# Final sums of a routed feed-forward kernel: fifteen read buffers, and whole tiles given to GpSimd or to VectorE

**Trace summary.** The page is one execution under the profiler, slowest core; times in us unless marked ns, Lnnn a source line. Parts: engine busy times, 40 slices in busy tenths (PEclk is TensorE's granted clock), DMA queues, the critical chain, the costliest instruction groups (busy, mean ns, idle before and its releaser), DMA issues.

```text
span 696.8 us, 13079 instructions
## 1 busy us (share of the span) xinstructions
PE 643.6 (92%) x3644; PEld 521.5 (75%) x3644; DVE 577.0 (83%) x933; ACT 396.3 (57%) x568; POOL 341.7 (49%) x434
## 2 busy tenths in 40 slices
PE   3799999999999988999979999999999999999881
PEld 2465656566666625999969999999999999999870
DVE  5478899999999876887588989989989889895793
ACT  4677788788887763112246566566565565664100
POOL 5467778787887540063213543442434435312534
PEclk9899999999999998999999999999999999999996
DMA  6463444443434520303669999999999999972776
GB/s 208 124 205 106 128 132 127 127 129 118 154 108 140 192 84 8 125 1 91 215 178 303 296 290 294 300 293 296 276 314 282 292 303 302 283 230 88 250 239 250
DMA packets 90846, 137.34 MB, mean 197 GB/s; under 512 B 11096, under 2 KB 51032, under 8 KB 90816
## 3 DMA queue, kind: packets, MB, share of 16 engines
q1 hardware_dynamic: 83456, 112.84, 52.4%
q0 software_dynamic: 7360, 24.12, 10.3%
HBM read 99.70 MB, written 20.97 MB: 173 GB/s over the span
## 4 chain that ended last, share of the span: by engine, by line
PE 50%; DVE 5%; DMA 3%; issue 2%; POOL 1%; SPq 1%; ACT 0%; POOLq 0%; DVEq 0%; ACTq 0%
PE ps_h L1404 11%; PE ps_h L1405 11%; PE ps_h L1406 10%; PE ps_y L1421 6%; PE ps_y L1422 6%; PE ps_y L1423 5%; DVE x L1324 1%; DMA w_f<-in_L_ffn_w_dram 1%; PE ps_y L1431 1%; DMA xt<-ys 1%; DMA x_rows<-xn,slots_in 1%; SPq L45 1%; DVE x_lo L1147 1%; POOL x_rows L1003 0%; DVE g_f L1160 0%
## 5 line engine op out<-in xcount | busy, mean ns | idle before, releaser
L1404 PE MATMUL ps_h<-x_hi,w_hi 128*128 128x256 f32 x744 | 210.5, 283 | 6.8 <-DVE x_lo L1147 6.7
L1405 PE MATMUL ps_h<-x_lo,w_hi 128*128 128x256 f32 x744 | 209.9, 282 | 0.0
L1406 PE MATMUL ps_h<-x_hi,w_lo 128*128 128x256 f32 x744 | 209.0, 281 | 0.0
L1404 PEld LDWEIGHTS ps_h<-x_hi,w_hi 128*128 128x128 f32 x744 | 134.3, 181 | 8.9 <-DVE x_lo L1147 7.5
L1405 PEld LDWEIGHTS ps_h<-x_lo,w_hi 128*128 128x128 f32 x744 | 134.0, 180 | 1.2
L1406 PEld LDWEIGHTS ps_h<-x_hi,w_lo 128*128 128x128 f32 x744 | 134.8, 181 | 0.0
L683 PE MATMUL ps_o<-probs,v_t 128*128 128x512 f32 x256 | 119.8, 592 | 0.0
L1013 POOL DMA_INDIRECT ys<-y_sb,slots_out x46 | 50.6, 1100 | 99.6 <-ACT y_sb L1089 85.5
L524 DVE TENSOR_REDUCE qmax<-ps_max 128x2 fp32r<-128x1024 f32 x64 | 78.3, 1224 | 16.0 <-PE ps_max L639 13.7
L86 DVE TENSOR_TENSOR w_lo<-w_f,w_hi 128x1408 fp32r<-128x1408 f32 x50 | 79.0, 1618 | 7.2 <-ACT w_hi L75 6.4
L1078 ACT ACTIVATE silu<-ps_h 128x256 f32<-128x256 f32 (+1 forms) x93 | 33.9, 373 | 78.0 <-PE ps_h L1406 77.3
(11 more groups left out here) (148 smaller groups left out, 1180.0 us busy)
## 6 DMA issues: line engine op xcount, KB each, us to landing
w_f<-in_L_ffn_w_dram SPq DMA_DIRECT2D x46, 704.0 KB
w_f<-in_L_ffn_w_dram SPq DMA_DIRECT2D x23, 512.0 KB, 4.7
xt<-x_rows SPq DMA_DIRECT2D x184, 64.0 KB, 5.8
xd<-in_x_dram SPq DMA_DIRECT2D x64, 128.0 KB, 2.6
kd<-in_ctx_dram SPq DMA_DIRECT2D x64, 128.0 KB, 2.6
xt<-ys SPq DMA_DIRECT2D x12, 512.0 KB, 5.3
w_f<-in_L_ffn_w_dram SPq DMA_DIRECT2D x23, 192.0 KB, 5.7
k_rows<-in_ctx_dram SPq DMA_DIRECT2D x64, 64.0 KB, 2.0
```

Of the source, the lines that this page charges most:

```text
L1404: nc.tensor.matmul(acc, hi[:, c, cols], x_hi[b][:, c, :], start=c == 0, stop=False)
L1405: nc.tensor.matmul(acc, hi[:, c, cols], x_lo[b][:, c, :], start=False, stop=False)
L1406: last = nc.tensor.matmul(acc, lo[:, c, cols], x_hi[b][:, c, :], start=False, stop=c == KC - 1)
```

**Old kernel.**

| | before |
|---|---|
| median of 3 runs | 698.32 us (697.02 to 700.04) |
| profiled execution: time, span | 698.72 us, 696.8 us |
| TensorE matmul busy | 643.6 us (92%) |
| VectorE busy | 577.0 us (83%) |
| ScalarE busy | 396.3 us (57%) |
| GpSimd busy | 341.7 us (49%) |
| HBM read, written | 99.70 MB, 20.97 MB |

**Computes.**

```
x = x + attention(layernorm(x), ctx)                  # x: 4 x 512 x 512, 2048 rows of 512
x = x + ffn(layernorm(x))
ffn: scores = sigmoid(xt @ gate_w.T)                  # 8 experts, the best 2 of each row, H = 352
     routed = sum over the two experts of combine * ((silu(xt @ w1[e]) * (xt @ w3[e])) @ w2[e])
     shared = (silu(xt @ sw1) * (xt @ sw3)) @ sw2
     return routed + shared
```

**Patch.** Nine more buffers are used for the reads: the float32 weights (three), and the high and low parts of the second set of weights (six), free by then. So 15 of the 16 tiles are read at once, as soon as ys is stored and the last weights have been split. GpSimd finishes tiles 0 to 4 alone: it adds one plane to x1, then the other. VectorE does the same for tiles 5 to 15, in two instructions for each tile, the second of which waits for the first. VectorE's places for sums stay, with other tiles: 5, 6, 7 and 8, 9 and 10, and 11 to 15, where 0 and 1, 2 and 3, 4 to 6, 7 to 9, and 10 to 15 were.

```diff
--- before.py
+++ after.py
@@ -784,9 +784,16 @@
     x_blocks = [xt[:, b, 0:2 * L].rearrange("p (j q f) -> p j q f", j=2, q=4) for b in range(2)]
     x_turned = [xt[:, 2 + b, 0:KC * GROUP].rearrange("p (c t) -> p c t", c=KC) for b in range(2)]
 
-    NZ = 6
+    def pair_of(tile):
+
+        return tile.rearrange("p c h -> p (c h)")[:, 0:2 * L].rearrange("p (j l) -> p j l", j=2)
+
     both = [xt[:, c, 0:2 * L].rearrange("p (j l) -> p j l", j=2) for c in range(4)]
     both += [x_rows[:, 2 * c:2 * c + 2, :] for c in range(2)]
+    both += [pair_of(f[:, :, :]) for f in weights["f"]]
+    both += [pair_of(half[1][part][:, :, :]).bitcast(F32) for half in (w_hi, w_lo) for part in range(3)]
+    NZ = len(both)
+    POOL_TILES, DVE_TILES = range(0, 5), range(5, NT)
 
     slots_in = [sb(f"slots_in{p}", [P, 2], U32) for p in range(2)]
     slots_out = [sb(f"slots_out{p}", [P, 2, 2], U32) for p in range(2)]
@@ -853,7 +860,7 @@
         upper_made weights_made parts_made place_made row_made spot_made entries_placed table_step src_made dst_made
         xhi_made xlo_made hu_ready silu_made gf_made ghi_made
         glo_made y_ready y_taken out_stored upper_hi_made upper_lo_made lower_hi_made lower_lo_made ins_made outs_made
-        turned w1_landed w3_landed w2_landed gather_passed sp_passed both_summed combined""".split()
+        turned w1_landed w3_landed w2_landed gather_passed sp_passed dve_plane pool_plane pool_combined dve_combined""".split()
     S = {n: sem(n) for n in names}
     x_landed = [sem(f"rows_landed{p}") for p in range(2)]
     blocks_landed = [sem(f"blocks_landed{p}") for p in range(2)]
@@ -938,10 +945,15 @@
 
         sp.wait_ge(y_stored[0], 32 * ((NX + 1) // 2))
         sp.wait_ge(y_stored[1], 32 * (NX // 2))
+        sp.wait_ge(S["upper_lo_made"], 2 * (NX + 1))
+        sp.wait_ge(S["lower_lo_made"], 2 * (NX + 1))
         for t in range(NZ):
             load_both(t)
         for t in range(NT):
-            sp.wait_ge(S["combined"], t + 1)
+            if t in POOL_TILES:
+                sp.wait_ge(S["pool_combined"], t + 1)
+            else:
+                sp.wait_ge(S["dve_combined"], t - DVE_TILES[0] + 1)
             if t + NZ < NT:
                 load_both(t + NZ)
             if t >= 2 * NA:
@@ -1036,10 +1048,12 @@
                 step(k * 2 + p, p, k)
         for s in range(NX - 5, NX):
             step(s, s % 2, s // 2)
-        for t in range(NT):
+        for n, t in enumerate(POOL_TILES):
             pool.wait_ge(both_landed[t % NZ], 16 * (t // NZ + 1))
-            nc.gpsimd.tensor_tensor(both[t % NZ][:, 0, :], both[t % NZ][:, 0, :], both[t % NZ][:, 1, :],
-                                    ALU.add).then_inc(S["both_summed"], 1)
+            nc.gpsimd.tensor_tensor(x1[:, t, :], x1[:, t, :], both[t % NZ][:, 0, :], ALU.add).then_inc(S["pool_plane"], 1)
+            pool.wait_ge(S["pool_plane"], n + 1)
+            nc.gpsimd.tensor_tensor(x1[:, t, :], x1[:, t, :], both[t % NZ][:, 1, :],
+                                    ALU.add).then_inc(S["pool_combined"], 1)
 
     def steps(eng, step):
 
@@ -1318,11 +1332,14 @@
         def combine(tiles):
 
             for t in tiles:
-                dve.wait_ge(S["both_summed"], t + 1)
+                n = t - DVE_TILES[0]
+                dve.wait_ge(both_landed[t % NZ], 16 * (t // NZ + 1))
                 if 2 * NA <= t < NT - 2:
                     dve.wait_ge(S["y_taken"], 2 * NX + t + 1)
-                nc.vector.tensor_tensor(x1[:, t, :], x1[:, t, :], both[t % NZ][:, 0, :],
-                                        ALU.add).then_inc(S["combined"], 1)
+                nc.vector.tensor_tensor(x1[:, t, :], x1[:, t, :], both[t % NZ][:, 0, :], ALU.add).then_inc(S["dve_plane"], 1)
+                dve.wait_ge(S["dve_plane"], n + 1)
+                nc.vector.tensor_tensor(x1[:, t, :], x1[:, t, :], both[t % NZ][:, 1, :],
+                                        ALU.add).then_inc(S["dve_combined"], 1)
 
         def at(s, G, ahead):
             return isinstance(s, int) and s == G - NA + ahead
@@ -1333,8 +1350,8 @@
                 upper_low(s + 3, 1 - p, 0)
                 upper_low(s + 3, 1 - p, 1)
             if at(s, LAST, 0):
-                combine(range(10, NT))
-                dve.wait_ge(S["combined"], NT)
+                combine(range(11, NT))
+                dve.wait_ge(S["dve_combined"], len(DVE_TILES))
             if not routed(s):
                 add_x1(s)
             if at(s, 1, 0):
@@ -1346,9 +1363,9 @@
             if at(s, 1, 0):
                 place_entries(4)
             if at(s, NA + NX, 0):
-                combine((0, 1))
+                combine((5,))
             if at(s, NA + NX, 1):
-                combine((4, 5, 6))
+                combine((7, 8))
             if at_least(s, -2) and at_most(s, NX - 3):
                 turn(s + 2, h + 1, p)
             if at_most(G, LAST - 2):
@@ -1369,9 +1386,9 @@
             if at(s, 1, 0):
                 place_entries(7)
             if at(s, NA + NX, 0):
-                combine((2, 3))
+                combine((6,))
             if at(s, NA + NX, 1):
-                combine((7, 8, 9))
+                combine((9, 10))
 
         nc.vector.memset(ones_b[:, :], 1.0).then_inc(S["consts_set"], 1)
         for s in range(-NA, 2 - NA):
```

**Estimate beforehand.** At the end each engine was taken to bind in turn, TensorE waiting for VectorE's x_lo, then VectorE waiting for GpSimd's sums. 4.3 us saved less 2.3 lost gives 2.0: 698.3 - 2.0 = 696.3 us, range 693.2 to 698.9 us.

**Outcome.** New time over old: 0.9972, so close to no change.

| | before | after |
|---|---|---|
| median, 20 executions each | 696.95 us | 695.83 us |
| profiled execution: time, span | 698.72, 696.8 us | 693.57, 691.7 us |
| VectorE busy | 577.0 us | 577.1 us |
| GpSimd busy | 341.7 us | 339.4 us |

The ratio after / before is 0.9972, 95% interval 0.9959 to 0.9985: about 2.0 us of 697 (0.28%) faster, clear of the noise and within half a per cent. It is the ratio of the means (697.48 and 695.52 us); the medians alone lie 1.1 us apart.

The account below looks back on a forecast made before the run.

Parts of the forecast that it names:

- VectorE's last stretch: From 670.72 us to the end: 18 adds without waiting and the hidden parts take about 14.6 us instead of 19.0, 4.3 saved.
- The loss ahead of x_lo: Before TensorE's last shared group: later reads, waiting for tile 5 and GpSimd overlap shift TensorE, 2.3 us lost.
- waiting for tile 5: Ahead of x_lo: VectorE, ready at 655.77 us, waits some 1.4 us for tile 5, estimated at about 657.2 us.
- overlap with GpSimd: Ahead of x_lo: GpSimd works without a gap until about 666 us, slowing VectorE's adds; costs 0.9 us more.
- The way to the slower side: Tile 5 comes at 660 us, hidden parts meet GpSimd adds, TensorE loses 8 us: 702.3 us; chance of slower 0.12.

**Why the sum came out right while two of its terms did not.**

**The main cause.** The kernel is 2.0 us faster (ratio 0.9972) because GpSimd no longer works to the end: what VectorE's last stretch wins (4.2 us in the traces) had been lost before it (4.1 us), and the 2.8 us behind VectorE's last additions are what is left. The kernel before made its last GpSimd sum at 689.0 us, and the instruction DRAIN that closes GpSimd's program needed 7.6 us from there; the last store had landed 3.2 us before it was over. After the change GpSimd's last sum ends 28 us before the last store has landed, and the span ends 0.6 us behind that store instead of 3.4 us: the 2.8 us. With one memset of 0.10 us put back at the end of GpSimd, and nothing else, the changed kernel took a ratio of 1.0028 (1.0005 to 1.0051) to the kernel before: the gain was gone, and 2 us more.

**VectorE's last stretch: the size as forecast, the account of it in part.** The forecast was that 18 sums without waiting take about 14.6 us with the hidden parts, where the kernel before took 19.0 us for its sums and waits, 4.3 us saved. The stretch went from 672.61 to 687.39 us, 14.8 us, 4.2 us saved. Every sum took 0.68 or 0.69 us, and the two of one tile start 0.71 to 0.73 us apart. But the forecast counted ten tiles in the 19.0 us, and the trace has twelve, 4 to 15 (it left out 7 to 9, the row of three sums at 678.02 us), and waiting for GpSimd was only 4.8 us of them. The twelve sums took 10.9 us, as three of them ran at 1.7 to 1.8 us beside GpSimd, and the 18 took 12.0 us; the hidden parts went from 3.3 to 2.8 us. So 4.8 us of waits and 0.5 us went, and 1.1 us came.

**The loss ahead of x_lo: the right place, too small.** The forecast was 2.3 us: 1.4 us of waiting for tile 5, whose read is issued later than before, and 0.9 us of overlap with GpSimd. The trace has 4.1 us. TensorE's start came 2.6 us later, near the forecast, but by other parts. GpSimd now works without a gap, so a g_hi and g_lo of 0.29 and 0.43 us took 0.82 and 1.40 us and made VectorE 1.6 us late even before its wait; the wait for tile 5 was 1.1 us; the two sums of tile 5 took 2.3 us where those of tiles 0 and 1 had taken 3.4, 1.1 us less; and x_lo took 3.42 us instead of 2.36, 1.1 us more (1.58 + 1.10 - 1.12 + 1.06 = 2.62). The overlap, taken together, is 1.5 us and not 0.9. That the wait of 1.1 us came near the estimate of 1.4 is partly luck: tile 5 came 12.1 us after the last w_lo and not 10.8, and VectorE was late by about as much.

The step that failed is what followed from the late start, which the sum did not have at all. TensorE stood idle for 4.60 us instead of 1.99, and then ran for about 4 us at a granted clock of 0.56 and 0.59, a mix of the two levels 1.2 and 2.4 GHz. From its start to the addition of the second ps_y it needed 8.9 us instead of 7.4, waiting for nothing in between in either kernel: 1.5 us more. With the sum of tile 5 moved behind x_lo, the idle time was 1.49 us, the clock stayed at 1.00, and the kernel took 689.57 us, ratio 0.9880, so this loss was large and avoidable. The wait for tile 5 is not needed for it: with the fifteen buffers but the sums divided as before, VectorE waited for nothing ahead of x_lo, and TensorE was idle for 4.92 us, since g_hi, g_lo and x_lo took 2.95 us longer beside GpSimd than in the kernel before.

The Trainium skill, "TensorE: Matmul & The Clock Gate", section "What's actually happening", says that the clock has a half and a full level and nothing between; the trace agrees: the stretch of 2 us at 0.56 holds both, as the clock was 0.50 from 662.5 us, and the one at 0.59 too, as it was 0.50 to 665.5 us and 1.00 from 666 us. The Trainium skill, "SBUF — State Buffer", section "Who interferes with whom", says that a VectorE instruction with two SBUF inputs and a GpSimd instruction that reads SBUF exclude each other; the trace agrees in direction, with 0.69 us for a sum alone and 1.65 us beside GpSimd.

**The tail: a term the forecast left out.** It took the time from the start of VectorE's last two additions, of the last ps_y, to the end as unchanged. It shrank from 7.1 to 4.3 us, 2.8 us. The last store landed 3.7 us after that start in both, so all of it is GpSimd's DRAIN. So the three terms are 4.1 us lost, 4.2 us won and 2.8 us won, 2.9 us in the two traces, against 2.3 lost and 4.3 won in the forecast. The forecast of 2.0 us hit the measured 2.0 us because an unseen gain of 2.8 us and a loss set 1.8 us too low cancelled in part, and because the timed gain is 0.9 us under that of the two traces: that is luck, not a complete account. VectorE's saving, which was its main argument, was nearly all eaten before the last group.

**The way to the slower side: half of it happened.** It said that tile 5 would come late and GpSimd's sums would meet the hidden parts, costing TensorE 8 us. Tile 5 came 12.1 us after the last w_lo, where that way had it at 13.6 us; one g_hi and g_lo ahead of x_lo did meet GpSimd, and with the clock TensorE lost 4.1 us. (Its time of 702.3 us does not follow from its 8 us: 698.3 - 4.3 + 8 is 702.0 us.)

**Buffers or division.** The new division with only six buffers gave a ratio of 0.9958 (0.9938 to 0.9978), like the changed kernel, so the buffers are not what its gain needs. The fifteen buffers with the old division gave 0.9872 (0.9854 to 0.9890), 688.89 us. The waits for GpSimd before the change came from late reads: GpSimd itself waited for reads eleven times, 21.2 us, in the kernel before, and with fifteen buffers twice, 8.1 us, 6.6 of them ahead of its first sum; reading ahead alone ends them while GpSimd keeps one of the two sums of each tile. What stays open is how much would be gained on top of the 688.89 us by moving the first sums behind x_lo; the two were not tried together.

**What to carry to other kernels.**

Ahead of the split or copy that TensorE waits for, put no work that can stand behind it, and look at what runs on GpSimd beside it: here two sums of one tile with a wait of 1.1 us, and a GpSimd without gaps, cost 4.1 us, 1.5 us of them by a clock that fell around 4.6 us of idle TensorE. Look at when each engine closes its program, not only at the last computing instruction; an engine with a long DRAIN should get its last work early. When the change has two parts that may each remove the same wait, cost them apart, since here the deeper reading alone was better than the two together, by 4.0 us in the traces and by 7 us in the timed ratios.

**What the hardware showed that was not expected.**

- GpSimd's DRAIN at the end of the last block ended 7.6 us after its last instruction in all six kernels (before, after and the four variants), whatever that was: among them a sum of 1.26 us (before), a sum of 1.61 us (after), a memset of 0.10 us. At the end of the first block (attention) it took 0.39 us in the kernel before and ended 0.1 us after GpSimd's last instruction. In the last block of the kernel before SyncE's took 0.007 us, ScalarE's 0.41 us, VectorE's 1.2 us (0.9 us in the changed kernel) and TensorE's 2.9 us. Why GpSimd needs 7.6 us at the end of the second block and not of the first stays open; the second differs in that GpSimd issues indirect transfers there, and that was not tested.
- Around 4.4 to 4.9 us of idle TensorE the granted clock fell, to 0.50 to 0.56 in its lowest stretch of 2 us, in four kernels (the changed one, with the late memset, with six buffers, and the old division with fifteen), and it stayed at 1.00 through 1.5 and 2.0 us of idle time in two (tile 5 behind x_lo, before). From TensorE's start to the addition of the second ps_y the four needed 8.8 to 9.9 us and the kernel before 7.4 us. The 9.9 us are those of six buffers, where the clock was still at 0.50 from 666 to 668 us.
